# First attention of a two-layer transformer kernel: scores from stacked Q and K, softmax sums by ones beside V

### What is the reference?

```python
xq = (q @ wq).reshape(16, 112, 16, 16).transpose(0, 2, 1, 3)      # q = layernorm(x)
xk = (ctx @ wk).reshape(16, 375, 16, 16).transpose(0, 2, 1, 3)
xv = (ctx @ wv).reshape(16, 375, 16, 16).transpose(0, 2, 1, 3)
scores = einsum('bhqd,bhkd->bhqk', xq, xk) / 4 + mask
attn = softmax(scores, axis=-1)
x = x + einsum('bhqk,bhkd->bhqd', attn, xv).transpose(0, 2, 1, 3).reshape(16, 112, 256) @ wo
x = x + moe0(layernorm(x));  x = x + attention1(layernorm(x), ctx);  x = x + moe1(layernorm(x))
```

### What was edited?

Q and K of a head are no longer contracted over 128 partitions in three passes. DMA copies the 16 rows of a head's high and low parts into three groups of 16 partitions each (K: high, high, low; Q: high, low, high), for two heads at partitions 0 and 64, so that one matmul over 48 partitions makes the scores. Q is projected for two batches at once. The sums of P come from matmuls with ones, in the layout of the values, so that the transposing and spreading of sums go; V is laid out with zeros between pairs of heads and the output weights are loaded densely. ScalarE makes all copies of transposed P, into 12 buffers instead of 8. The fixed places of the projections and the routing in the loop are moved, loads are reordered, and the ring of early weight buffers is 3 instead of 4.

```diff
-NR, NR0, NSTG = 10, 4, 4
+NR, NR0, NSTG = 10, 3, 4
+KTERMS, QTERMS = (0, 0, 1), (0, 1, 0)
+STACKED = 16 * 2 * 3 * 4
+NPT = 12
...
             def head_scores(n):
-                b, h = divmod(n, H)
-                u, g = b % 2, h // 8
-                e.wait_ge(q_done, b + 1)
-                e.wait_ge(kl_done, 2 * b + g + 1)
+                b, i = divmod(n, H)
+                j, up = i // 2, 64 * (i % 2)
+                if i == 0:
+                    e.wait_ge(*stacked(d_kst, b))
+                    e.wait_ge(*stacked(d_qst, b // 2))
                 if n >= 3:
                     e.wait_ge(min_done, n - 2)
-                three(ps[0:S, n % 3, 0:KP], [((QH[:, u, h, :], QL[:, u, h, :]), (KH[:, u, g, :], KL[:, u, g, :]))], e).then_inc(qk_done, 1)
+                o = b % 2 * S
+                e.matmul(ps[0:S, n % 3, 0:KP], QST[up:up + 48, b // 2 % 2, j, o:o + S], KST[up:up + 48, b % 2, j, :],
+                         start=True, stop=True).then_inc(qk_done, 1)
...
-            def heads_values(n0):
+            def heads_values(n0, part):
...
                 for c in range(3):
-                    for j in range(4):
-                        n = n0 + j
-                        t = e.matmul(ps[32 * j:32 * j + 32, 5, g * S:(g + 1) * S], VV[:, b % 2, c, n % H, :],
-                                     PT[:, n % 8, c * S:(c + 1) * S], start=c == 0, stop=c == 2)
-                t.then_inc(pv_done, 1)
+                    for up in range(2):
+                        for m in range(4):
+                            n = n0 + 2 * m + up
+                            v = (VV[:, b % 2, c, 4 * g + m].rearrange("p a d -> p (a d)"), cst[0:KC, C_SUM:C_SUM + 48])[part]
+                            t = e.matmul(ps[32 * m:32 * m + 32, 5, o:o + S], v[:, 16 * up:16 * up + 32], PT[:, n % NPT, c * S:(c + 1) * S],
+                                         start=c == 0 and up == 0, stop=c == 2 and up == 1)
+                if part == 1:
+                    t.then_inc(pv_done, 1)
...
-                if n >= 8 and n % 4 == 0 and n - 8 < N:
-                    heads_values(n - 8)
+                if 0 <= n - 12 < N and n % 8 == 4:
+                    heads_values(n - 12, 0)
+                if 0 <= n - 14 < N and n % 8 == 6:
+                    heads_values(n - 14, 1)
...
-                e.activation(PP[:, n % 4, :], NS[:, n % 4, :], ACT.Exp, bias=MN[:, n % 4:n % 4 + 1], scale=-1.0,
-                             accum_out=SM[:, b % 2, h:h + 1]).then_inc(exp_done, 1)
+                e.activation(PP[:, n % 4, :], NS[:, n % 4, :], ACT.Exp, bias=MN[:, n % 4:n % 4 + 1], scale=-1.0).then_inc(exp_done, 1)
...
             def sums_inverse(b):
-                e.wait_ge(exp_done, H * (b + 1))
-                e.reciprocal(SM[:, b % 2, :], SM[:, b % 2, :]).then_inc(rc_done, 1)
...
+                e.wait_ge(pv_done, 2 * (b + 1))
+                e.reciprocal(OR[:], ps[:, 5, 2 * S:4 * S]).then_inc(rv, 1)
+                Chain.n += 1
...
+            def stack(dst, halves, terms, landed):
+
+                for up in range(2):
+                    for t in range(3):
+                        p = 64 * up + 16 * t
+                        for m in range(4):
+                            r = 16 * (2 * m + up)
+                            e.dma_start(dst[p:p + 16, m::4, :].bitcast(F32), halves[terms[t]][r:r + 16, :, :].bitcast(F32)).then_inc(landed, 16)
+
+            def stack_k(b):
+                e.wait_ge(kl_done, 2 * b + 2)
+                if b >= 2:
+                    e.wait_ge(qk_done, H * (b - 1))
+                stack(KST[:, b % 2], (KH, KL), KTERMS, d_kst[b % 2])
+
+            def stack_q(p):
+                e.wait_ge(ql_done, p + 1)
+                if p >= 2:
+                    e.wait_ge(qk_done, 2 * H * (p - 1))
+                stack(QST[:, p % 2], (QH, QL), QTERMS, d_qst[p % 2])
```

More of the change, by code:

```diff
@@ L116, in build_kernel @@
         CL = sb("CL", [128, 2, KP], F32R, at=A)
[L117 to L126, removed]
+        XH = sb("XH", [128, 2, 2, S], F32R, at=A)
+        XL = sb("XL", [128, 2, 2, S], F32R, at=A)
+        QH = sb("QH", [128, 2, 2 * S], F32R, at=A)
+        QL = sb("QL", [128, 2, 2 * S], F32R, at=A)
+        KH = sb("KH", [128, 2, KP], F32R, at=A)
+        KL = sb("KL", [128, 2, KP], F32R, at=A)
+        QST = sb("QST", [128, 2, H // 2, 2 * S], F32R, at=A)
+        KST = sb("KST", [128, 2, H // 2, KP], F32R, at=A)
+        VV = sb("VV", [KC, 2, 3, H // 2, 3, HD], at=A)
         NS = sb("NS", [S, 4, KEYS], at=A)
@@ L184, in build_kernel @@
         wh_done, wl_dve, wl_pool = sem("wh_done"), sem("wl_dve"), sem("wl_pool")
[L185 to L189, removed]
+        ch_done, cl_done, xh_done, xl_done, qh_done, ql_done, kh_done, kl_done, v_done = (sem(n) for n in (
+            "ch_done", "cl_done", "xh_done", "xl_done", "qh_done", "ql_done", "kh_done", "kl_done", "v_done"))
+        d_qst, d_kst = sems("d_qst", 2), sems("d_kst", 2)
+        qk_done, min_done, exp_done, pt_done, cp_done, pv_done, orm_done, xadd_done = (sem(n) for n in (
+            "qk_done", "min_done", "exp_done", "pt_done", "cp_done", "pv_done", "orm_done", "xadd_done"))
         var1, rs1, xn1, eps = (sem(n) for n in ("var1", "rs1", "xn1", "eps"))
@@ L311, in project_x, with project_q @@
                 pe_x_transposes(e, XN[:, b, :], bk).then_inc(full(bk), 1)
[L313 to L317, removed]
+            def project_q(p):
+                bk = pe_bank(e, ("q", p), ql_done, p + 1)
+                if p == 0:
+                    e.wait_ge(w_lo, 2)
+                e.wait_ge(xl_done, 2 * p + 2)
+                xh, xl = (v.rearrange("p k b s -> p k (b s)") for v in (XH[:], XL[:]))
                 for g in range(2):
-                    m = three(ps[:, bk, g * S:(g + 1) * S],
-                              [((wqh[:, k, g * 128:(g + 1) * 128], wql[:, k, g * 128:(g + 1) * 128]), (XH[:, k, :], XL[:, k, :]))
+                    m = three(ps[:, bk, g * 2 * S:(g + 1) * 2 * S],
+                              [((wqh[:, k, g * 128:(g + 1) * 128], wql[:, k, g * 128:(g + 1) * 128]), (xh[:, k, :], xl[:, k, :]))
                                for k in range(2)], e)
@@ L337, in project_v @@
                                            (wvh[:, k, :], wvl[:, k, :])) for k in range(2)], e).then_inc(full(bk), 1)
[L339 to L348, removed]
             def project_out(b):
@@ L352, in project_out @@
                 if b == 0:
-                    e.wait_ge(d_wo, 64)
+                    e.wait_ge(d_wo, 16)
                 e.wait_ge(orm_done, b + 1)
-                for g in range(4):
-                    m = e.matmul(ps[0:S, bk, 0:D], OR[:, g * S:(g + 1) * S], wos[:, g, :], start=g == 0, stop=g == 3)
+                for g in range(2):
+                    m = e.matmul(ps[0:S, bk, 0:D], OR[:, g * S:(g + 1) * S], wos[:, g, :], start=g == 0, stop=g == 1)
                 m.then_inc(full(bk), 1)
@@ L394, in head_transposes @@
                 t.then_inc(pt_done, 1)
-            def heads_values(n0):
[L397 to L403, removed]
-                for c in range(3):
-                    for j in range(4):
-                        n = n0 + j
-                        t = e.matmul(ps[32 * j:32 * j + 32, 5, g * S:(g + 1) * S], VV[:, b % 2, c, n % H, :],
-                                     PT[:, n % 8, c * S:(c + 1) * S], start=c == 0, stop=c == 2)
-                t.then_inc(pv_done, 1)
-            project_x(0)
-            project_q(0)
+            def heads_values(n0, part):
+                b, i0 = divmod(n0, H)
+                g = i0 // 8
+                if part == 0:
+                    e.wait_ge(cp_done, n0 + 8)
+                    e.wait_ge(v_done, 3 * b + 3)
+                    if b and g == 0:
+                        e.wait_ge(orm_done, b)
+                o = (2 * part + g) * S
+                for c in range(3):
+                    for up in range(2):
[6 more added lines that the diff above has]
+                    t.then_inc(pv_done, 1)
             for g in range(2):
                 project_k(0, g)
+            for b in range(2):
+                project_x(b)
+            project_q(0)
             for c in range(3):
@@ L422, in pe_attention0 @@
                     head_scores(n)
-                if n >= 8 and n % 4 == 0 and n - 8 < N:
-                    heads_values(n - 8)
+                if 0 <= n - 12 < N and n % 8 == 4:
+                    heads_values(n - 12, 0)
+                if 0 <= n - 14 < N and n % 8 == 6:
+                    heads_values(n - 14, 1)
                 if b + 1 < B:
[L426 to L433, removed]
-                if 1 <= b <= B:
[L435 to L439, removed]
+                    if h in (1, 3):
+                        project_k(b + 1, (h - 1) // 2)
+                    if h in (5, 8, 10):
+                        project_v(b + 1, (5, 8, 10).index(h))
+                if b % 2 == 0 and b + 2 < B:
+                    if h in (7, 9):
+                        project_x(b + 2 + (h - 7) // 2)
```

(192 more changed lines are left out.)

110 lines of the change are left out of this document (28 added, 82 removed).

### What did one profiled run look like?

The page is one execution under the profiler, slowest core; times in us unless marked ns, Lnnn a source line. Parts: engine busy times, 40 slices in busy tenths (PEclk is TensorE's granted clock), DMA queues, the critical chain, the costliest instruction groups (busy, mean ns, idle before and its releaser), DMA issues.

```text
span 1238.7 us, 25020 instructions
## 1 busy us (share of the span) xinstructions
PE 1068.6 (86%) x8731; PEld 986.5 (80%) x8731; DVE 741.5 (60%) x2063; ACT 548.0 (44%) x1387; POOL 553.2 (45%) x542
## 2 busy tenths in 40 slices
PE   3999998998999897499999956774299999999995
PEld 3989887887888785399999954553299999999994
DVE  4555574566466545477566636676567767777341
ACT  2776774775576564354444413321133333433220
POOL 5443344345344421445334458436335555545422
PEclk9999997999799997699999988986599999999997
DMA  9932233001002100444444346642514443334101
GB/s 270 295 95 77 76 88 94 15 21 33 18 17 79 31 2 4 140 127 133 139 141 119 105 149 181 188 138 80 178 60 105 135 120 98 100 107 103 19 3 19
DMA packets 89709, 120.74 MB, mean 97 GB/s; under 512 B 7520, under 2 KB 79808, under 8 KB 89184
## 3 DMA queue, kind: packets, MB, share of 16 engines
q1 hardware_dynamic: 79216, 100.73, 27.3%
q0 software_dynamic: 10352, 18.15, 6.2%
HBM read 81.03 MB, written 38.88 MB: 97 GB/s over the span
## 4 chain that ended last, share of the span: by engine, by line
PE 77%; DVE 9%; POOL 4%; issue 4%; DMA 2%; ACT 1%; another core or an unknown queue 1%; SPq 0%; POOLq 0%; DVEq 0%; ACTq 0%
PE ps L270 56%; PE ps L393 7%; PE ps L407 4%; PE ps L356 3%; POOL gth L1541 1%; PE ps L347 1%; PE ps L465 1%; PE ps L621 1%; POOL rs L1407 1%; PE ps L284 1%; DVE X L1286 1%; DVE XN L1086 1%; DVE st L1079 1%; POOL xg_scratch L1423 1%
## 5 line engine op out<-in xcount | busy, mean ns | idle before, releaser
L1496 POOL TENSOR_TENSOR HTL<-GT,HTH 128x280 fp32r<-128x280 f32 x128 | 127.8, 999 | 243.4 <-DVE HTH L1237 243.4
L270 PE MATMUL ps<-XGH,WH 128*128 128x280 f32 (+1 forms) x768 | 223.5, 291 | 10.8 <-DVE XGL L1223 8.9
L270 PE MATMUL ps<-XGL,WH 128*128 128x280 f32 (+1 forms) x768 | 223.7, 291 | 0.0
L270 PE MATMUL ps<-XGH,WL 128*128 128x280 f32 (+1 forms) x768 | 223.4, 291 | 0.0
L1123 DVE CUSTOM_DVE_ANT_0 NS<-ps,negm 112x375 f32<-112x375 f32 x256 | 139.3, 545 | 101.9 <-PE ps L270 82.8
L270 PE MATMUL ps<-WH,HTH 128*112 128x256 f32 x568 | 161.7, 285 | 0.3 <-POOL HTL L1496 0.3
L270 PEld LDWEIGHTS ps<-XGH,WH 128*128 128x128 f32 x768 | 148.5, 193 | 13.8 <-DVE XGL L1223 10.7
L270 PE MATMUL ps<-WH,HTL 128*112 128x256 f32 x568 | 159.3, 280 | 0.0
L270 PE MATMUL ps<-WL,HTH 128*112 128x256 f32 x568 | 159.3, 280 | 0.0
L729 ACT ACTIVATE PP<-NS,MN 112x375 f32<-112x375 f32 x256 | 154.6, 604 | 10.4 <-DVE MN L1123 9.9
L270 PEld LDWEIGHTS ps<-XGH,WL 128*128 128x128 f32 x768 | 148.6, 194 | 0.0
(11 more groups left out here) (223 smaller groups left out, 2446.8 us busy)
## 6 DMA issues: line engine op xcount, KB each, us to landing
WG<-in_v SPq DMA_DIRECT2D x48, 512.0 KB
WG<-in_w SPq DMA_DIRECT2D x32, 512.0 KB
xg_scratch<-zero SPq DMA_DIRECT2D x8, 1876.0 KB, 10.4
CT<-in_ctx_t SPq DMA_DIRECT2D x32, 375.0 KB, 3.5
CN<-in_ctx_n SPq DMA_DIRECT2D x16, 375.0 KB
XG<-xg_scratch SPq DMA_DIRECT2D x8, 586.2 KB, 4.3
xg_scratch<-zero SPq DMA_DIRECT2D x8, 560.0 KB, 8.1
XG<-xg_scratch SPq DMA_DIRECT2D x8, 560.0 KB, 4.7
```

Source lines behind the costliest of these rows:

```text
L270: m = e.matmul(out_ap, l, r, start=n == 0, stop=n == len(steps) - 1)
L1496: e.tensor_tensor(HTL[:, f, cols], GT[:, gi % 3, :], HTH[:, f, cols], ALU.subtract).then_inc(hl_pool[layer], 1)
```

### How fast was the old version?

| | before |
|---|---|
| median of 3 runs | 1241.17 us (1234.98 to 1241.69) |
| profiled execution, its own time | 1240.48 us |
| its span in the trace | 1238.7 us |
| TensorE matmul busy | 1068.6 us (86%) |
| VectorE busy | 741.5 us (60%) |
| ScalarE busy | 548.0 us (44%) |
| GpSimd busy | 553.2 us (45%) |
| chain that ended last: share of TensorE | 77% |
| mean DMA rate | 97 GB/s |

### Did it help?

New time over old: 1.1177, so slower.

The change makes the kernel slower: 1383.79 us (median of 10 runs, 1374.58 to 1389.26) against 1237.47 us before, a ratio of 1.1177 with a 95% interval of 1.1145 to 1.1209. The profiled execution spans 1387.6 us against 1238.7 us.

What follows compares the result with a forecast made beforehand. TensorE was taken to bound the first attention; about 3.5 us less a batch, 56 us in all, and perhaps 10 us at start and end gave 1174 us from 1237.47, between 1138 and 1212.

Steps and rivals of the forecast that it cites:

- TensorE sets the pace before the change: First attention: TensorE sets the pace, about 26 us a batch, with some 30 us over the stage in stretches of lower clock.
- One pass instead of three saves 0.29 us a head: Scores of a head: three passes take 0.44 us, one about 0.15 us, so stacking saves 4.7 us a batch.
- The stacks go by DMA a batch ahead: Stacking of Q and K: some 1.5 MB a batch by DMA, off the path if they land in time.
- The start gives back 10 us: Start with only needed loads ahead, together with shorter sums at the end: may give back 10 us.
- The values cost 2.2 us a batch more: Values on TensorE: four blocks of 24 instructions, 0.54 us each, become eight, 2.2 us more a batch.
- ScalarE stays under TensorE with all the copies: First attention: ScalarE loses the accumulator read, takes every copy, and should stay under TensorE's 22.4 us a batch.
- The strongest way to slower: First attention: TensorE waiting for ScalarE at many heads gets clock 0.77; 22.4 us a batch becomes 29, the time 1260 us.
- Three early weight buffers instead of four cost little: Early weight loads: having three buffers instead of four was said to cost little, with no figure given.
- The net of the forecast: First attention: savings less the added values come to about 3.5 us a batch, 56 us in all.

### Why was the prediction wrong?

The kernel became slower, 1383.79 us against 1237.47 us, for two reasons in the first attention that the prediction did not have. One is SyncE's issue of the stacking DMAs, 0.64 us each and 72 in two batches. The other is that a score matmul over 48 partitions between matmuls over more costs TensorE as much as the three full passes it replaced. With both taken away (no stacks after the first ones, scores over all 128 partitions) the kernel took 1225.44 us, and the span from the first score to the last fell from 565.8 us to 400.4 us, under the 448.8 us before the change. Each taken away alone left the kernel slower than before: 1302.27 us in the fastest run without the DMAs, 1335.53 us without the 48 rows.

- **TensorE sets the pace before the change, 26 us of work a batch at full clock and some 30 us of disturbed stretches.** Nothing contradicted it: eight of the sixteen batches before the change took 26.0 us from first score to first score. After the change SyncE's issue of the stacks stands in the chain of waits with 16% of the whole span.
- **One pass instead of three saves 0.29 us a head, 4.7 us a batch.** This step failed. The 0.15 us of a pass was read from matmuls that follow one another over the same 128 rows, with the next weights loaded ahead. After the change a head took 0.86 us of TensorE against 0.83 us before. With the score over 128 partitions a head took 0.49 us, a saving of 0.34 us, a little more than forecast. With the 48 rows kept, no further stacks, and two heads' scores side by side, a head took 0.55 us. So what costs is a lone 48 row score between matmuls over more rows. That the cost is the change of rows is argued from the weight loads, none of which goes ahead across it; a drain of the array was not seen in a row of its own. The Trainium skill, in TensorEngine Tiling (Array Packing), Key Properties, says that "Mode switching requires drain: Changing tiling mode (not just tile) drains the TensorE", and that different tiles can load weights and multiply in parallel; the traces agree with both, with 0.35 us from a lone 48 row score to the next instruction, and 0.36 us for two of them in different halves of the partitions.
- **The stacks go by DMA a batch ahead, off the path if they land in time.** This step failed too: the bytes were weighed, the number of DMAs was not. A stack is 24 DMAs at 0.64 us each. Q is ready only about when the batch ahead of it begins, and the next K stands behind it in the same queue: 34.6 us from Q ready (225.5 us) to the score that waits (260.16 us), 48 issues and 2.16 us to land, against a batch that TensorE was to do in 22.4 us. With a quarter of the bytes in the same number of DMAs the span of the scores stayed at 565.7 us, so it is the issue and not the traffic. The Trainium skill, in DMA: Bandwidth & Descriptors, Issuing engines are not separate DMA queues, calls the sequencer's time for a DMA usually small relative to the DMA itself; here it was 0.59 us beside 2.1 us to land, and 24 in a row made it the larger.
- **The start gives back 10 us.** Also wrong, by the cost of the issues: the first K and Q are 48 DMAs, issued from 17.3 to 47.9 us, and the first score came at 49.4 us instead of 27.5.
- **The values cost 2.2 us a batch more.** About right: from its start to the next instruction a block of 48 instructions took 1.29 us after the change and a block of 24 took 0.71 us before (209.57 to 210.28), so four blocks a batch cost 2.3 us more. The 0.54 us that the forecast took for a block of 24 is the time of its loads alone.
- **ScalarE stays under TensorE with all the copies.** Right: TensorE waited for an exponential 9.8 us in all over the heads, and 14.4 us with both costs away.
- **The strongest way to slower: a lower clock for a TensorE that waits for ScalarE, 1260 us.** The clock did fall, from a mean of 0.922 over the profiled run to 0.848, but ScalarE was seldom what TensorE waited for. Often it was the stacking DMAs: the clock was 1.00 from 227 to 253 us, a wait of 6.19 us, then 0.59 from 260 to 300 us. Not always: it was 0.52 from 215 to 225 us behind a wait of 1.33 us for VectorE, and 0.57 from 555 to 605 us with no wait for K. The low clock made the two costs larger than their waits: only 46.2 us of the heads' 565.8 are waits for K.
- **Three early weight buffers instead of four cost little.** Not so little: ScalarE waited 18.23 us for a block of expert weights where the experts begin, and so copied the gathered rows 6.8 us after TensorE began to transpose them, not 1.0 us as before. That this comes of the missing buffer is argued from the code; no run put the buffer back.

The net of the forecast held once the two costs were away: a batch at full clock took 22.4 us in the mean, the figure that the forecast gives, and the heads were 48.4 us shorter than before the change, against 56. What still parted 1225.44 us from the forecast's 1174 were the start, 22 us longer instead of 10 shorter, 11 us behind the last score, and these 8 us of the heads.

What stays open is why the clock falls without long waits: it was 0.57 from 555 to 605 us with TensorE shown busy 46.84 us of 50, and 1.00 at 47.05 us of 50 from 355 to 405 us with the scores over 128 partitions and no further stacks. No run varied what fell together there. Some 4 of the 10 us behind the last score were not traced, and no kernel was tried that makes all stacks in fewer DMAs, that issues K ahead of Q, or that keeps both the stacks and the pairs.

### What carries over to other kernels?

Before a matmul is made cheaper by using fewer rows of the array, look at what stands beside it: a time read in a run of matmuls over equal rows does not hold between matmuls over other rows. Here, putting two such matmuls side by side brought a head from 0.86 to 0.55 us, and filling the unused rows with zeros brought it to 0.49 us. Before work is moved to DMA, count the DMAs and multiply by the issue time that the trace shows for their queue, in the order in which that queue will see them, and set the sum against one turn of the loop.

### What did the hardware show that was not expected?

- The issue of a stacking DMA on SyncE's queue took 592 ns in the median for 47.0 KB and for 11.8 KB alike.
- Two fp32r matmuls over 48 partitions, 376 columns each, in partitions 0 to 47 and 64 to 111 and into different PSUM banks, took 0.36 us together and 0.35 us when alone between wider ones.
- Without the stacks the time varied from 1302.27 to 1355.33 us between runs of one kernel on one chip, with the mean clock from 0.897 to 0.845; with the scores over 128 partitions as well it stayed within 1223.75 to 1226.51 us.
